# Another order of the instructions of every engine, with all masked queries on ScalarE, in a fused attention and FP4 feed-forward layer

### What is the reference?

```python
def reference(x, Wq, Wk, Wv, Wo, w_gate, w_up, w_down):   # x: 8 x 512 x 128
    def attn(x):
        q, k, v = (einsum('oi,bsi->bso', W, x) split into 16 heads of 8)
        score = where(causal, q @ k.T / sqrt(8), -inf)
        return einsum('oi,bsi->bso', Wo, softmax(score) @ v)
    def fp4_linear(x, w):      # blocks of 16 along the last dimension
        return einsum('bsk,nk->bsn', fp4_quant_dequant(x), fp4_quant_dequant(w))
    def ffn(x):
        h = silu(fp4_linear(x, w_gate)) * fp4_linear(x, w_up)
        return fp4_linear(h, w_down)
    x = x + attn(layernorm(x))
    return x + ffn(layernorm(x))
```

### What was edited?

`ORDER` is replaced for all engines. The steps are the same but for two things: the four copies of the first half's masked queries (QS.0.0 to QS.0.3) move from VectorE to ScalarE, where QS.1 already were, and the fillers between the last steps are 62 small matmuls in place of 41 (D.1.24, 11, 4, 20 and 3). The PSUM bank of nearly every step changes. Besides, the quantisation drops its buffer for the rounded sum and writes the sum into the destination instead.

```diff
--- before.py
+++ after.py
@@ -66,48 +66,48 @@
 
 ORDER = {
     "pe":
-        "D.0.10:7 C.0.1:01 C.0.0:23 XNT.0:4 TP.0:4 XNT.1:5 PQ.0:6 PK.0:7 PK.1:5 PQ.1:4 TP.1:7 VP:5 S.0.0 S.0.1 "
-        "C.1.2:76 S.1.2 C.2.2:24 S.2.2 C.1.1:03 S.1.1 C.3.3:26 S.3.3 T.0.0:1 C.1.0:37 S.1.0 E.0.1:16 E.0.0:25 C.3.4:70 "
-        "S.3.4 T.1.0:4 C.2.1:26 C.2.4:31 S.2.1 E.1.0:40 E.1.1:75 S.2.4 PV.0.2.0:0 PV.0.3.0:0 PV.0.1.0:0 C.1.3:46 "
-        "C.3.2:53 S.1.3 S.3.2 PV.0.0.0:0 C.2.3:71 PV.1.1.0:2 PV.1.0.1:2 PV.1.1.1:2 PV.1.0.0:2 OT.0:5 C.2.6:06 T.3.1:3 "
-        "S.2.3 S.2.6 T.1.1:3 C.3.6:54 S.3.6 E.1.3:37 E.1.2:06 W.2:5 T.2.1:3 ONT.0:1 C.2.5:74 S.2.5 E.2.2:30 W.0:5 "
-        "OP.0:1 T.2.2:3 C.2.0:74 W.1:6 PV.1.2.1:2 PV.1.2.0:2 PV.1.3.0:2 PV.1.3.1:2 E.2.5:63 E.2.4:05 S.2.0 E.3.3:12 "
-        "OT.1:0 C.2.7:63 S.2.7 E.3.2:54 E.2.3:27 ONT.1:3 T.2.0:1 T.2.3:6 C.3.1:50 S.3.1 E.2.0:12 E.2.7:46 E.2.1:57 "
-        "XT.0:0 C.3.0:12 OP.1:3 C.3.7:76 S.3.7 E.2.6:05 S.3.0 PV.2.1.1:5 PV.2.2.1:5 PV.2.3.0:5 PV.2.0.0:5 PV.2.2.0:5 "
-        "PV.2.1.0:5 PV.2.2.2:5 PV.2.3.2:5 PV.2.0.1:5 PV.2.3.1:5 PV.2.1.2:5 PV.2.0.2:5 T.3.0:3 T.3.3:2 G.0:1 OT.2:3 "
-        "C.3.5:25 U.0:6 XT.1:0 ONT.2:3 E.3.1:74 E.3.6:30 S.3.5 E.3.0:61 OP.2:4 G.1:0 U.1:5 T.3.2:2 E.3.7:16 E.3.4:23 "
-        "E.3.5:07 PV.3.3.1:6 PV.3.0.1:6 PV.3.1.1:6 PV.3.0.0:6 PV.3.3.3:6 PV.3.3.2:6 PV.3.0.3:6 PV.3.1.0:6 PV.3.1.2:6 "
-        "PV.3.1.3:6 PV.3.2.0:6 PV.3.2.2:6 PV.3.3.0:6 PV.3.0.2:6 PV.3.2.3:6 PV.3.2.1:6 XT.2:4 OT.3:6 G.2:4 U.2:0 "
-        "ONT.3:6 OP.3:6 HT.1:2 D.1.4:5 DN.1:2 D.1.3:5 HT.0:6 D.1.2:5 DN.0:6 XT.3:2 G.3:2 U.3:6 D.1.11:5 HT.2:2 D.1.1:5 "
-        "DN.2:2 D.1.20:5 HT.3:2 DN.3:2",
+        "D.0.10:7 XNT.0:0 C.0.1:12 PQ.0:0 TP.0:3 PK.0:4 C.0.0:56 XNT.1:4 S.0.0 S.0.1 PQ.1:3 C.1.2:40 VP:7 C.1.3:25 "
+        "S.1.3 S.1.2 T.0.0:6 PK.1:7 C.2.0:43 TP.1:1 C.1.0:26 S.2.0 S.1.0 E.0.1:07 C.1.1:51 T.1.1:3 S.1.1 E.0.0:04 "
+        "C.2.4:63 C.2.3:72 S.2.3 S.2.4 C.2.5:05 T.1.0:1 S.2.5 E.1.2:24 E.1.3:17 E.1.0:36 T.2.2:2 C.2.2:05 S.2.2 "
+        "E.1.1:14 PV.0.1.0:3 PV.0.2.0:3 PV.0.3.0:3 PV.0.0.0:3 C.2.6:56 C.3.2:02 C.2.1:47 S.2.1 S.2.6 S.3.2 E.2.5:13 "
+        "W.0:7 OT.0:6 PV.1.2.1:3 PV.1.1.0:3 PV.1.3.0:3 PV.1.1.1:3 PV.1.2.0:3 PV.1.3.1:3 PV.1.0.1:3 PV.1.0.0:3 T.2.1:6 "
+        "ONT.0:2 T.2.0:1 C.2.7:47 C.3.3:50 OT.1:3 S.2.7 E.2.2:62 S.3.3 E.2.0:31 ONT.1:4 OP.0:2 C.3.0:67 S.3.0 E.2.1:53 "
+        "T.2.3:1 OP.1:4 W.2:0 C.3.5:73 S.3.5 E.2.4:15 E.2.3:06 PV.2.0.1:2 PV.2.0.0:2 T.3.1:3 C.3.7:15 S.3.7 E.2.6:07 "
+        "PV.2.2.1:2 PV.2.0.2:2 PV.2.1.1:2 C.3.1:06 C.3.6:43 S.3.6 E.2.7:71 PV.2.1.0:2 PV.2.2.0:2 PV.2.1.2:2 PV.2.2.2:2 "
+        "S.3.1 E.3.2:31 E.3.3:75 PV.2.3.0:2 PV.2.3.1:2 PV.2.3.2:2 T.3.3:3 XT.0:6 W.1:1 C.3.4:04 OT.2:2 S.3.4 E.3.7:63 "
+        "ONT.2:2 G.0:1 OP.2:2 XT.1:0 U.0:6 T.3.2:4 T.3.0:0 G.1:5 E.3.6:41 E.3.1:60 E.3.0:23 E.3.5:47 E.3.4:61 U.1:3 "
+        "PV.3.0.0:2 PV.3.3.2:2 PV.3.1.0:2 PV.3.3.3:2 PV.3.3.0:2 PV.3.0.1:2 PV.3.3.1:2 PV.3.1.3:2 PV.3.1.2:2 PV.3.2.0:2 "
+        "PV.3.0.3:2 PV.3.0.2:2 PV.3.2.2:2 PV.3.2.1:2 PV.3.1.1:2 PV.3.2.3:2 XT.2:4 HT.0:7 OT.3:2 G.2:4 ONT.3:2 U.2:7 "
+        "OP.3:2 HT.1:3 DN.0:6 DN.1:3 D.1.24:5 XT.3:3 G.3:3 U.3:2 D.1.11:5 HT.2:3 D.1.4:5 DN.2:3 D.1.20:5 HT.3:3 "
+        "D.1.3:5 DN.3:3",
     "act":
-        "XNTD.0 TPD.0 XNTD.1 TPD.1 KD.0 KD.1 QS.1.0 TPD.2 QS.1.1 TPD.3 VD.0 QS.1.2 VD.1 QS.1.3 TD.0.0 X.0.2 X.0.3 "
-        "X.0.0 X.0.1 TD.1.0 X.1.1 X.1.0 X.1.3 X.1.2 OD.0 TD.3.1 TD.1.1 X.1.6 X.1.7 X.1.4 TD.2.1 W.2 X.1.5 OND.0 X.2.4 "
-        "W.0 X.2.5 TD.2.2 W.1 OD.1 XD.0 X.2.11 X.2.8 X.2.10 X.2.9 X.3.7 X.3.6 X.3.4 X.2.6 TD.2.0 TD.2.3 X.3.5 X.2.7 "
-        "X.2.1 X.2.0 X.2.15 OND.1 X.2.3 X.2.2 XTD.0 X.2.14 X.2.13 X.2.12 XD.1 OD.2 TD.3.0 TD.3.3 SI.0 XTD.1 OND.2 "
-        "X.3.2 X.3.3 X.3.13 X.3.12 X.3.0 X.3.1 SI.1 TD.3.2 X.3.14 X.3.15 X.3.9 X.3.11 X.3.8 X.3.10 XD.2 OD.3 XTD.2 "
-        "SI.2 OND.3 HTD.1 YD.1 XD.3 HTD.0 YD.0 XTD.3 SI.3 HTD.2 YD.2 HTD.3 YD.3",
+        "XNTD.0 QS.0.0 QS.0.1 KD.0 QS.0.2 QS.0.3 XNTD.1 TPD.0 TPD.1 QS.1.0 QS.1.1 QS.1.2 VD.0 VD.1 QS.1.3 TD.0.0 KD.1 "
+        "TPD.2 TPD.3 X.0.2 TD.1.1 X.0.3 X.0.0 X.0.1 TD.1.0 X.1.5 X.1.4 X.1.6 X.1.0 X.1.7 TD.2.2 X.1.1 X.1.3 OD.0 X.1.2 "
+        "X.2.11 W.0 X.2.10 OD.1 OND.0 TD.2.1 TD.2.0 X.2.5 X.2.4 X.2.0 OND.1 X.2.1 X.2.3 X.2.2 TD.2.3 W.2 XD.0 X.2.9 "
+        "X.2.8 X.2.6 TD.3.1 XD.1 X.2.7 X.2.12 X.2.13 X.2.15 X.2.14 X.3.5 X.3.4 OD.2 TD.3.3 XTD.0 X.3.6 W.1 X.3.7 OND.2 "
+        "X.3.14 SI.0 XTD.1 X.3.15 TD.3.2 TD.3.0 SI.1 XD.2 X.3.12 X.3.13 X.3.2 X.3.1 X.3.3 X.3.0 X.3.9 X.3.8 X.3.11 "
+        "X.3.10 OD.3 XTD.2 HTD.0 SI.2 OND.3 HTD.1 YD.0 YD.1 XTD.3 XD.3 SI.3 HTD.2 YD.2 HTD.3 YD.3",
     "dve":
-        "ST.0 ST.1 OWN XN.0 w_absmax.0 w_scale.0 XN.1 w_absmax.1 w_scale.1 w_absmax.2 QS.0.0 w_scale.2 QS.0.1 "
-        "w_inverse.1 QS.0.2 w_inverse.0 QS.0.3 w_inverse.2 M.0.0 M.0.1 M.0.2 M.1.5 M.2.4 M.1.4 M.0.3 M.1.3 M.3.7 M.3.6 "
-        "w_binade.1 M.1.2 M.1.1 M.1.0 M.2.5 w_binade.2 w_binade.0 M.3.9 M.3.8 M.2.2 M.2.3 M.2.8 M.2.9 M.1.7 M.3.4 "
-        "M.3.5 M.1.6 NO.0 M.2.6 M.2.13 M.2.12 M.2.7 M.3.12 M.3.13 M.2.11 M.2.10 AD.0 NM.0 x_absmax.0 x_scale.0 "
-        "x_inverse.0 x_quotient.0 x_binade.0 M.2.1 M.2.0 NO.1 M.2.15 M.2.14 x_rounded.0 x_rest.0 x_quantised.0 M.3.2 "
-        "M.3.3 AD.1 M.3.14 M.3.15 M.3.0 M.3.1 NM.1 x_absmax.1 x_scale.1 x_inverse.1 x_quotient.1 x_binade.1 "
-        "x_rounded.1 x_rest.1 x_quantised.1 NO.2 HG.0 HM.0 h_absmax.0 h_scale.0 h_inverse.0 h_quotient.0 h_binade.0 "
-        "M.3.11 M.3.10 AD.2 h_rounded.0 HG.1 HM.1 h_absmax.1 h_scale.1 h_inverse.1 NM.2 x_absmax.2 h_quotient.1 "
-        "x_scale.2 x_inverse.2 x_quotient.2 x_binade.2 x_rounded.2 x_rest.2 x_quantised.2 h_rest.0 h_binade.1 "
-        "h_rounded.1 NO.3 h_rest.1 h_quantised.1 HG.2 AD.3 HM.2 h_absmax.2 h_scale.2 NM.3 h_quantised.0 x_absmax.3 "
-        "x_scale.3 x_inverse.3 x_quotient.3 x_binade.3 x_rounded.3 x_rest.3 x_quantised.3 h_inverse.2 h_quotient.2 "
-        "h_binade.2 h_rounded.2 h_rest.2 HG.3 h_quantised.2 HM.3 h_absmax.3 h_scale.3 h_inverse.3 h_quotient.3 "
-        "h_binade.3 h_rounded.3 h_rest.3 h_quantised.3",
+        "ST.0 OWN XN.0 ST.1 w_absmax.0 w_absmax.1 XN.1 w_absmax.2 w_scale.1 w_scale.0 w_inverse.0 w_inverse.1 "
+        "w_scale.2 M.0.0 M.0.3 M.0.2 M.0.1 w_binade.0 M.1.4 M.1.6 M.1.5 w_inverse.2 M.1.7 M.2.1 M.2.0 M.1.0 M.1.1 "
+        "M.1.2 M.1.3 M.2.7 M.2.6 M.2.8 M.2.9 M.2.11 M.2.10 w_binade.2 w_binade.1 M.2.4 M.2.5 M.2.3 M.2.13 M.3.4 M.2.2 "
+        "NO.0 M.3.5 M.2.12 NO.1 M.2.14 M.2.15 M.3.6 AD.0 M.3.7 M.3.1 M.3.0 NM.0 AD.1 M.3.11 M.3.10 NM.1 x_absmax.1 "
+        "x_absmax.0 x_scale.0 x_inverse.0 M.3.14 x_scale.1 M.3.15 x_inverse.1 x_quotient.0 x_binade.0 M.3.13 "
+        "x_rounded.0 x_quotient.1 x_rest.0 M.3.12 x_quantised.0 M.3.3 M.3.2 x_binade.1 x_rounded.1 x_rest.1 "
+        "x_quantised.1 NO.2 M.3.8 M.3.9 AD.2 HG.0 HM.0 h_absmax.0 NM.2 h_scale.0 x_absmax.2 h_inverse.0 h_quotient.0 "
+        "x_scale.2 h_binade.0 x_inverse.2 HG.1 x_quotient.2 h_rounded.0 x_binade.2 h_rest.0 x_rounded.2 HM.1 x_rest.2 "
+        "h_quantised.0 x_quantised.2 h_absmax.1 h_scale.1 h_inverse.1 h_quotient.1 h_binade.1 h_rounded.1 NO.3 "
+        "h_rest.1 h_quantised.1 HG.2 AD.3 HM.2 h_absmax.2 NM.3 h_scale.2 x_absmax.3 x_scale.3 x_inverse.3 x_quotient.3 "
+        "x_binade.3 x_rounded.3 x_rest.3 x_quantised.3 h_inverse.2 h_quotient.2 h_binade.2 h_rounded.2 h_rest.2 HG.3 "
+        "h_quantised.2 HM.3 h_absmax.3 h_scale.3 h_inverse.3 h_quotient.3 h_binade.3 h_rounded.3 h_rest.3 "
+        "h_quantised.3",
     "pool":
-        "ONES.1 ONES.0 PAD LN.0 LN.1 KS.0.0 KS.1.0 KS.0.1 w_nudged.0 KS.0.2 w_nudged.2 KS.0.3 w_nudged.1 KS.1.1 "
-        "w_quotient.0 KS.1.2 w_quotient.2 KS.1.3 w_quotient.1 w_rounder.1 w_rounded.1 w_rounder.2 K.0.2 K.0.3 K.0.1 "
-        "K.0.0 w_rounded.2 K.1.0 K.1.1 w_rounder.0 w_rounded.0 w_rest.2 w_quantised.2 w_rest.0 w_quantised.0 w_rest.1 "
-        "w_quantised.1 K.1.2 K.1.3 RS.0 K.2.2 K.3.1 K.2.1 K.2.0 RS.1 K.2.3 K.3.0 RS.2 K.3.3 K.3.2 RS.3",
+        "LN.0 LN.1 KS.0.0 w_nudged.0 ONES.0 KS.0.1 w_quotient.0 ONES.1 KS.0.2 KS.0.3 w_rounder.0 w_rounded.0 "
+        "w_nudged.1 w_nudged.2 KS.1.0 KS.1.1 w_quotient.1 KS.1.2 w_rest.0 K.0.3 w_quotient.2 K.0.1 K.0.0 K.0.2 "
+        "w_rounder.2 w_quantised.0 K.1.2 K.1.0 K.1.1 K.1.3 w_rounder.1 w_rounded.2 w_rest.2 w_quantised.2 w_rounded.1 "
+        "KS.1.3 RS.0 w_rest.1 K.2.0 RS.1 PAD K.2.2 K.2.1 K.2.3 w_quantised.1 RS.2 K.3.1 K.3.3 K.3.0 K.3.2 RS.3",
     "sp":
-        "OUT.1 OUT.0 OUT.2 OUT.3",
+        "OUT.0 OUT.1 OUT.2 OUT.3",
 }
 
 CHAIN = ("o_drained", "o_turned", "o_inverted", "o_normalised", "on_turned", "on_drained", "o_projected",
@@ -211,9 +211,9 @@
         hqT = sb("hqT", [P, NT, FP])
         ys = sb("ys", [P, NT, D])
         xq = sb("xq", [P, NT, D])
-        xv, xc, xt = (sb(f"x_{n}", [P, NT, D]) for n in ("quotient", "binade", "sum"))
-        hv, hc, ht = (sb(f"h_{n}", [P, NT, F]) for n in ("quotient", "binade", "sum"))
```

(20 more changed lines are left out.)

### Where does the old version spend its time?

How to read it: one execution, slowest core, us unless ns; L and a number is a source line. 1 busy time by engine, 2 the same in 40 slices (tenths; PEclk the granted TensorE clock), 3 DMA queues, 4 the chain that set the end, 5 groups by cost and what they waited for, 6 DMA issues and landing times.

```text
span 85.0 us, 2448 instructions; the slowest of 8 cores (84.6 to 85.0 us)
## 1 busy us (share of the span) xinstructions
PE 75.6 (89%) x1008; PEld 56.4 (66%) x1008; DVE 65.1 (77%) x168; ACT 42.0 (49%) x102; POOL 37.0 (44%) x74
## 2 busy tenths in 40 slices
PE   4977999999999999999999999999998885877660
PEld 1324996549487558889877787696897474656540
DVE  3967949889984799357866498999999989999700
ACT  3913791004936124996898634488772324222120
POOL 6472299924899999991314630003630030000000
PEclk9999999999999999999999999999999999999999
DMA  0973000000000000000000000000000001000101
GB/s 5 202 191 127 0 0 12 0 0 4 0 0 8 0 0 0 8 0 0 4 8 0 0 8 0 0 8 0 0 8 0 0 0 31 7 24 8 31 0 31
DMA packets 1707, 1.53 MB, mean 18 GB/s; under 512 B 160, under 2 KB 1568, under 8 KB 1696
## 3 DMA queue, kind: packets, MB, share of 16 engines
q1 hardware_dynamic: 1424, 1.25, 6.2%
q10 hardware_dynamic: 272, 0.13, 0.5%
HBM read 1.11 MB, written 0.26 MB: 16 GB/s over the span
## 4 chain that ended last, share of the span: by engine, by line
PE 77%; DVE 7%; ACT 6%; issue 4%; POOL 4%; POOLq 0%
PE bank L782 18%; PE bank L810 15%; PE bank L828 11%; PE bank L868 6%; PE bank L769 4%; PE bank L795 3%; PE bank L889 2%; PE bank L739 2%; ACT hqT L521 2%; PE bank L883 2%; PE bank L876 2%; PE bank L851 2%; PE bank L838 2%; PE bank L898 2%; PE bank L730 1%
## 5 line engine op out<-in xcount | busy, mean ns | idle before, releaser
L672 DVE TENSOR_REDUCE tokq<-bank 128x1 f32<-128x384 f32 (+3 forms) x44 | 25.6, 635 | 7.3 <-PE bank L782 7.1
L580 ACT ACTIVATE pt<-bank 128x512 f32<-128x512 f32 (+1 forms) x44 | 21.5, 567 | 7.1 <-PE bank L810 7.0
L782 PE MATMUL bank<-kd,qs 32*128 32x128 f32 (+3 forms) x128 | 20.3, 461 | 0.0
L810 PE MATMUL bank<-qe,ks 32*128 32x128 f32 x320 | 18.3, 283 | 0.1
L503 POOL TENSOR_SCALAR_AFFINE_SELECT pt<-pt 128x512 f32<-128x512 f32 x16 | 10.3, 658 | 18.2 <-ACT pt L580 18.2
L810 PEld LDWEIGHTS bank<-qe,ks 32*128 32x128 f32 x320 | 16.2, 186 | 1.2 <-DVE tokq L672 0.3
L828 PE MATMUL bank<-pt,vaug 128*32 128x128 f32 x320 | 10.0, 274 | 0.0
L782 PEld LDWEIGHTS bank<-kd,qs 32*128 32x128 f32 x128 | 8.5, 184 | 2.1 <-issue 0.6
L828 PEld LDWEIGHTS bank<-pt,vaug 128*32 128x32 f32 x320 | 8.4, 110 | 2.1 <-ACT pt L580 1.4
L721 PE MATMUL bank<-warm 128*128 128x128 bf16 (+1 forms) x51 | 6.9, 281 | 1.2 <-DVE warm L630 1.2
L521 ACT ACTIVATE qe<-bank 128x128 f32<-128x128 f32 (+2 forms) x11 | 3.4, 329 | 8.6 <-PE bank L795 8.5
(11 more groups left out here) (106 smaller groups left out, 122.2 us busy)
## 6 DMA issues: line engine op xcount, KB each, us to landing
wraw<-w_ffn SPq DMA_DIRECT2D x3, 192.0 KB, 5.2
wa<-w_attn SPq DMA_DIRECT2D x1, 256.0 KB, 4.7
out<-ys SPq DMA_DIRECT2D x4, 64.0 KB, 1.6
xs<-x ACTq DMA_DIRECT2D x1, 128.0 KB, 3.0
xs<-x SPq DMA_DIRECT2D x1, 128.0 KB, 2.8
```

The costliest lines, as they stand in the source:

```text
L580: nc.scalar.activation(pt_of(i)[:, ss[0]:ss[-1] + 1, a, 0:w], scores_of("E", i, u)[:, 0:len(ss) * w].rearrange("p (s n) -> p s n", s=len(ss)),
L672: nc.vector.tensor_reduce(maxima(i, a, ss), v, AX, ALU.max, negate=True).then_inc(s_reduced, 1)
L782: last = nc.tensor.matmul(scores_of("C", i, u)[:, k * w:(k + 1) * w], qs[group(a), ss[k], tile(i)], kd[group(a), 0:w], start=False, stop=( ...
L810: last = nc.tensor.matmul(scores_of("E", i, u)[:, o:o + P], ks[group(a), s, tile(j)], qe[group(a), i, s, :], start=True, stop=True)
```

### What were the times without the change?

| | before |
|---|---|
| device time, median of 3 (lowest to highest) | 87.65 us (87.22 to 99.8) |
| profiled execution: its own time / its span | 86.71 us / 85.0 us |
| spans of the 8 cores | 84.6 to 85.0 us |
| granted TensorE clock, mean of each core | 0.992 to 1.000 |
| TensorE matmul busy, core 5 | 75.6 us, 89% |
| VectorE busy | 65.1 us, 77% |
| ScalarE busy | 42.0 us, 49% |
| GpSimd busy | 37.0 us, 44% |
| chain that ended last, by engine | PE 77%, DVE 7%, ACT 6%, issue 4%, POOL 4% |

### What happened to the run time?

The edit saved 4.3% of the run time.

| | before | after |
|---|---|---|
| device time, median | 87.65 us | 83.61 us (83.59 to 83.72, 4 runs) |
| ratio, 95% interval | | 0.9565, [0.9522, 0.9609] |
| profiled execution / its span | 86.71 / 85.0 us | 83.72 / 82.0 us |
| TensorE matmul busy | 75.6 us | 71.8 us |
| VectorE / ScalarE / GpSimd busy | 65.1 / 42.0 / 37.0 us | 62.8 / 43.1 / 37.0 us |

A forecast was written before the change was run, and what follows sets the result against it. TensorE was taken to bound the kernel from 8 to 61 us, then the last tile's serial chain; 3.6 + 0.3 - 0.5 - 0.7 = 2.7 us off 87.65 gave 85.0 us, range 83.0 to 88.0.

The forecast's parts named there:

- TensorE's other steps: TensorE outside the S and E runs: no term in the sum, since the change removes no arithmetic.
- the start: Before the first scores: half 0 projected first, scores and maxima 1 to 1.5 us earlier, some TensorE idle, 0.5 us lost.
- the overlap: S and E steps on TensorE: neighbours on opposite row groups overlap; four strands fewer at about 0.9 us, 3.6 us gained.
- the tail: Between the last tile's steps: a stray 0.52 us quantisation goes, a 0.18 us one comes in, 0.3 us gained.
- The counting rule: Each unbroken run of S and E steps counts as the larger of its even and odd pairs: 28 strands before, 24 after.
- ScalarE's copies: Half 0's queries queue on ScalarE; four copies at about 0.4 us leave VectorE, with no term of their own.
- The rival: Overlapping runs claim four PSUM banks, TensorE stops 1 us at each of five late-tile runs: 90.0 us; slower by over 2%, 0.14.
- VectorE behind the last maximum: VectorE, full from 48 us on, has more of its work behind the last maximum: 0.7 us lost.

### Why the prediction came out right in direction and 1.4 us too high

The forecast was 85.0 us (83.0 to 88.0), faster by 2.7 us than a median of 87.65; the kernel takes 83.61 us, faster by 3.8 than the usual 87.4. The main cause of the outcome is that TensorE, full from 8 to 62 us, runs its scores steps S beside neighbours on the other row groups: the S and E runs shrank from 29.91 to 26.22 us. With six neighbouring pairs moved apart and nothing else, the kernel took 89.49 us, slower than before the change.

Two terms of the sum failed. The forecast put TensorE's other steps at nothing, because no arithmetic goes; they became 0.89 us shorter. And it took the start of one trace for the usual one and counted 0.5 us lost there, where about 0.1 us is. Of the 1.4 us by which the forecast was high, these two give 0.9 and 0.4; the overlap gives 0.1, the base (87.65 for 87.4) 0.2 and the difference between the changed kernel's trace and its median 0.1; the tail takes 0.3 back.

- **The overlap, forecast at 3.6 us** (28 strands of S and E steps before, 24 after, at 0.9 us each). It was 3.69. Five S steps stood alone before, for 1.07, 0.85, 1.06, 1.06 and 1.06 us, 5.10 in all; none does after, and the mixed runs grew by only 1.41 us. (The forecast places all five in the first 20 us; the last began at 21.63.) The counting rule, which takes the larger of even and odd pairs in a run, is too simple: S.3.4 and E.3.7, 1.06 and 1.09 us alone, took 1.10 us together, but five E steps in a row took 4.17 us, 0.83 each, against 1.09 alone. The rule's three strands would be 3.3 us. The mechanism is the one that was forecast; that its size fits so well is partly luck. The Trainium skill, in "TensorE: Matmul & The Clock Gate", Part 3, says that matmuls on different row groups run at the same time in the array; the pair of S.3.4 and E.3.7 agrees. The Trainium skill's "TensorEngine Tiling (Array Packing)", Key Properties, says that a change of the tiling mode drains the engine; lone steps dearer than those in a row fit that, but no run here separates it.
- **TensorE's other steps, left out of the sum.** They became 0.89 us shorter, 0.55 of it in the mask steps between the S and E runs (4.11 to 3.56 us for the same 20 steps). With the six pairs moved apart, the mask steps took 3.90 us and the PV steps 10.22 instead of 9.86 us. So these steps cost more when they break up a run; why, and what shortened the rest, stays open.
- **The start, forecast as 0.5 us lost.** In the two traces it is a loss of 0.86 us (S.0.0, the first scores step, 1.52 us earlier with 2.38 us of projections still to do). But the old start depends on when the first weight block lands, as VectorE waits for it ahead of the second half's normalisation: in the trace of a further execution of the kernel before, S.0.0 began at 11.8 to 12.4 us instead of 11.3 to 11.7, and that execution took 87.45 us, near the median of 87.4, while the first profiled one took 86.71. Against that start S.0.0 is 2.27 us earlier, and the loss is 0.1 us. In the new order S.0.0 began at 9.5 to 10.1 us in the changed kernel and in two more traces that keep this start, although in those two VectorE waited up to 0.66 and 0.68 us for the block instead of up to 0.29. That is where 0.7 of the 0.8 us lie that the first two traces do not show. It is read from traces; no run delayed the block alone.
- **What the early scores and ScalarE's copies are worth.** The forecast counted the move of four copies as nothing on the path. With those copies back on VectorE the kernel took 86.11 us: they came later, TensorE had a hole of up to 1.24 us instead of 0.29, and on two cores the granted clock then fell to 0.5. From S.0.0 on, cores without the fall were as fast as with the change. So the copies are on the path, at the head: ScalarE hands them over in time. With the first scores put back behind the second half's query and value projections the kernel took about 85.5 us, with a stop of 0.82 us for a maximum.
- **The rival, TensorE stopping at its head for maxima.** It did not come about in the changed kernel, but is real: joining two lone S steps in the old order saved about 1.0 us of TensorE's work but brought three such stops of 0.9, 0.8 and 0.4 us and a fall of the clock, and the kernel took 90.94 us. The overlap pays only in an order in which the maxima are there.
- **VectorE behind the last maximum, forecast as 0.7 us lost, and the tail, 0.3 us gained.** Together 0.4 us lost; from the end of the last PV step to the end the time grew from 20.07 to 20.80 us, 0.73 lost. Up to the normalisation of the last tile it grew by 1.4 us, since VectorE stood 2.25 us for U.1, the up projection of tile 1, behind the five E steps; from there on it shrank by 0.7 us (19.1 to 18.4). That U.1's place is the cause is read from the wait and the semaphore and was not tried.

### What carries over to other kernels?

Where an array is split in row groups, look in the engine's own list for lone steps: here a step of long moving streams came almost free beside another such step or beside many short matmuls on the other groups, while short ones in a row gained little. Such a regrouping must be placed against the producers that it waits for; here the same idea in the wrong order lost 3.5 us. And mark the first point behind which every core takes the same time: as long as the clock holds, the spread between cores and executions lies ahead of it here, and a median that differs from the profiled execution is best looked for there. Last, a sum that counts only the steps that the change was made for leaves out what it does to their neighbours, here 0.89 us.

### What did the runs show of the hardware?

- A hole of about 1 us in a busy TensorE can cost far more than itself. With the copies on VectorE, two cores with a hole of 1.24 us were granted 0.50 (1.2 GHz) for 3.4 us afterwards and took 73.5 us from S.0.0 instead of 71.9. A third core had the same 1.24 us hole and kept its clock. With two joined S steps, one to three cores of eight in an execution fell, in the profiled one for 6.8 us, and took about 3 us longer, and the metric of the slowest core took such a fall in each of the four executions of either kernel. That the holes brought the falls is argued from their order in time, and from five traces without such holes, which show no fall before the tail; a single stop of 0.82 us in another brought none either; a run that opens nothing but a hole was not made. The Trainium skill's "TensorE: Matmul & The Clock Gate", Part 1, says of the rise of the clock at a kernel's start that the monitor runs free of the kernel, so that the same kernel differs between runs; equal holes with unequal clocks fit that.
- In the profiled executions before and after, all eight cores ran at a granted clock of 0.99 to 1.00, with TensorE 89% and 88% busy.
- A scores step of 384 columns on two row groups took 0.85 us alone, and two of them on all four groups 0.86 us. S.2.2 before S.1.1, with streams of 384 and 256 columns, took 1.15 us for both against 1.91 apart, so steps of unequal streams overlapped as well.
